# The last two eighths of the first token block normalised by GpSimd instead of VectorE

### What does this kernel compute?

```python
xn = _layernorm(x, axis=-1)                 # x: 4 x 2048 x 4096, eps 1e-5
q, k, v = xn @ Wq.T + bq, xn @ Wk.T + bk, xn @ Wv.T + bv   # 32 query, 16 key/value heads of 128
s = causal_attention(q, k, v)               # softmax(q k^T / sqrt(32)) v
base = xn @ base_W.T
w = top_2_of_8(softmax(xn @ router_W.T))    # gates, renormalised
inc = ((xn @ lora_A) * w) @ lora_B          # 8 experts of rank 16
return x + s * silu(base + inc * 2.0)
```

### Which lines change?

The first block's parts 0 to 5 stay on VectorE; parts 6 and 7 (chunks 24 to 31) go to GpSimd, with a semaphore `xn_pool` of their own, and the K projection of that block waits on it for those chunks. GpSimd starts on the same condition as VectorE, `ln_row` at 6. The counts on `xn_op` of the later blocks fall by four; their work stays as it was.

```diff
+SHARE = 6
@@ tensor_program, proj_piece
                     if tile == ("K", 0, ts) and ch % 4 == 0:
-                        E.wait_ge(sem["xn_op"], 16 * ts + 2 * (ch // 4) + 2)
+                        if ts == 0 and ch >= 4 * SHARE:
+                            E.wait_ge(sem["xn_pool"], 2 * (ch // 4 - SHARE) + 2)
+                        else:
+                            E.wait_ge(sem["xn_op"], 16 * ts + 2 * (ch // 4) + 2 - (2 * (8 - SHARE) if ts > 0 else 0))
@@ vector_program
-                for q in range(8):
+                for q in range(8 if ts > 0 else SHARE):
                     xq = xn[:, ts, 4 * q:4 * q + 4, :]
-                    n = 16 * ts + 2 * q
+                    n = 16 * ts + 2 * q - (2 * (8 - SHARE) if ts > 0 else 0)
@@ gpsimd_program
             load_x(2)
             load_x(3)
+            E.wait_ge(sem["ln_row"], 6)
+            for q in range(SHARE, 8):
+                xq = xn[:, 0, 4 * q:4 * q + 4, :]
+                nc.gpsimd.tensor_mul(xq, xq, rb.unsqueeze(1).to_broadcast([128, 4, 512])).then_inc(sem["xn_pool"], 1)
+                E.wait_ge(sem["xn_pool"], 2 * (q - SHARE) + 1)
+                nc.gpsimd.tensor_add(xq, xq, mb.unsqueeze(1).to_broadcast([128, 4, 512])).then_inc(sem["xn_pool"], 1)
```

More of the change, by code:

```diff
@@ L338, in build_program @@
         for n in (["const_in", "cast_in", "konst_set", "sq_done", "sq_used", "p32_v", "p32_s", "mean_mm",
-                   "ln_row", "ln_act", "xn_op", "lg_mm", "lg_ev", "gate_v", "gate_s", "mid_mm", "mid_done",
+                   "ln_row", "ln_act", "xn_op", "xn_pool", "lg_mm", "lg_ev", "gate_v", "gate_s", "mid_mm", "mid_done",
                    "pj_mm", "kvq_free", "s_mm", "masked", "max_done", "exp_done", "t_mm", "t_ev", "o_mm",
```

### What does the profiler show before the change?

How to read it: one execution, slowest core, us unless ns; L and a number is a source line. 1 busy time by engine, 2 the same in 40 slices (tenths; PEclk the granted TensorE clock), 3 DMA queues, 4 the chain that set the end, 5 groups by cost and what they waited for, 6 DMA issues and landing times.

```text
span 1827.4 us, 35227 instructions; the slowest of 8 cores (1810.8 to 1827.4 us)
## 1 busy us (share of the span) xinstructions
PE 1687.2 (92%) x11496; PEld 1025.4 (56%) x11696; DVE 722.5 (40%) x1655; ACT 559.6 (31%) x1072; POOL 262.5 (14%) x345
## 2 busy tenths in 40 slices
PE   2799999999999999989999899999999899998886
PEld 0244456756656566646656466655666466654565
DVE  0655324443433334333433333333333343333455
ACT  3444023333322233222332223322323232323333
POOL 3000201121111111120211211120201211121001
PEclk9999999999999999999999999999999999999998
DMA  9990548796776766694774966685857957677447
GB/s 154 170 169 4 73 66 117 103 134 83 99 91 92 102 96 91 90 134 70 109 88 71 122 90 98 87 113 85 105 79 94 124 82 104 92 91 108 77 82 105
DMA packets 429917, 180.23 MB, mean 99 GB/s; under 512 B 316464, under 2 KB 424112, under 8 KB 425392
## 3 DMA queue, kind: packets, MB, share of 16 engines
q0 software_dynamic: 116688, 85.55, 37.0%
q1 hardware_dynamic: 308960, 75.63, 28.9%
q10 hardware_dynamic: 4096, 16.79, 3.9%
HBM read 154.35 MB, written 33.55 MB: 103 GB/s over the span
## 4 chain that ended last, share of the span: by engine, by line
PE 69%; DMA 15%; DVE 6%; issue 5%; ACT 2%; SPq 2%; ACTq 0%; DVEq 0%; POOL 0%; POOLq 0%
PE pj L402 37%; PE pj L414 19%; DMA pp<-pp 14%; PE Ob L531 5%; PE S L519 5%; DVE negm L620 2%; ACT pp L741 2%; DMA xn<-xb 2%; SPq L863 1%; PE S L453 1%; DVE xn L560 1%; DVE xn L562 1%; PE pj L420 1%; DVE S L618 1%; DVE gt L648 0%
## 5 line engine op out<-in xcount | busy, mean ns | idle before, releaser
L402 PE MATMUL pj<-xn,wr 128*128 128x512 bf16 x3706 | 874.8, 385 | 22.9 <-DVE xn L562 15.5
L402 PEld LDWEIGHTS pj<-xn,wr 128*128 128x128 bf16 x3840 | 372.7, 99 | 443.4 <-issue 54.3
L741 ACT ACTIVATE pp<-S,negm 128x1024 bf16<-128x1024 f32 (+2 forms) x378 | 323.9, 858 | 653.0 <-DVE negm L624 422.1
L414 PE MATMUL pj<-wfs,xn 128*128 128x256 bf16 x4096 | 476.6, 274 | 0.9 <-DVE gt L630 0.7
L414 PEld LDWEIGHTS pj<-wfs,xn 128*128 128x128 bf16 x4096 | 399.2, 98 | 67.4 <-issue 1.8
L620 DVE TENSOR_REDUCE negm<-S 128x1 f32<-128x1024 f32 (+2 forms) x378 | 343.3, 908 | 217.4 <-PE S L519 188.5
L835 POOL DMA_DIRECT2D out<-gt x128 | 110.5, 863 | 1081.8 <-DVE gt L648 1077.5
L648 DVE SCALAR_TENSOR_TENSOR gt<-Ob,rcp,gt 128x128 f32<-128x128 f32 x256 | 89.8, 351 | 382.7 <-PE Ob L531 354.8
L531 PE MATMUL Ob<-vt,pp 128*128 128x128 bf16 x2176 | 168.9, 220 | 65.5 <-DMA pp<-pp 55.1
L531 PEld LDWEIGHTS Ob<-vt,pp 128*128 128x128 bf16 x2176 | 141.3, 98 | 118.8 <-issue 82.2
L519 PE MATMUL S<-kT,qT 128*128 128x512 bf16 (+3 forms) x577 | 151.2, 347 | 12.8 <-ACT pp L741 6.8
(11 more groups left out here) (77 smaller groups left out, 439.0 us busy)
## 6 DMA issues: line engine op xcount, KB each, us to landing
wr<-wkqv POOLq DMA_DIRECT2D x120, 256.0 KB, 7.2
xn<-xb POOLq DMA_DIRECT2D x16, 1024.0 KB, 71.5
out<-xsel ACTq DMA_DIRECT2D x128, 128.0 KB, 2.8
wfs<-wf POOLq DMA_DIRECT2D x64, 256.0 KB, 9.7
out<-gt POOLq DMA_DIRECT2D x128, 128.0 KB, 4.0
pp<-pp SPq DMA_TRANSPOSE x384, 4.0
wfs<-wkqv POOLq DMA_DIRECT2D x2, 1024.0 KB, 67.8
kT<-wkqv POOLq DMA_DIRECT2D x1, 512.0 KB, 73.4
```

The source lines that it names most:

```text
L402: m = nc.tensor.matmul(dst[:, :], w[:, 128 * ch:128 * ch + 128], xn[:, ts, ch, :], start=(k == 0 and no == 0), stop=(k == 3 and no == 7))
L414: m = nc.tensor.matmul(dst, xn[:, tb // 4, ch, 128 * (tb % 4):128 * (tb % 4) + 128], wfs[:, 256 * ch:256 * ch + 256], start=(ch == 0), sto ...
L741: nc.scalar.activation(probs(n, k0, k1), scores(n)[:, 0:k1 - k0], AF.Exp, bias=negm[:, top:top + 1], scale=1.0, accum_out=rsum[:, c + h:c ...
```

### How fast was the old version?

| | before |
|---|---|
| time, median of 3 runs | 1830.54 us (1827.11 to 1830.65) |
| the profiled execution, its own time | 1828.96 us |
| its span (slowest core, 4) | 1827.4 us |
| spans of the 8 cores | 1810.8 to 1827.4 us |
| TensorE busy | 1687.2 us, 92% |
| VectorE busy | 722.5 us, 40% |
| ScalarE busy | 559.6 us, 31% |
| GpSimd busy | 262.5 us, 14% |
| mean granted TensorE clock, core 4 | 0.984 |

### What happened to the run time?

Slower: a run takes 0.80% more time than it did.

| | before | after |
|---|---|---|
| time, median | 1830.6 us (4 runs) | 1843.37 us (1841.56 to 1849.35, 4 runs) |
| ratio after to before, 95% interval | | 1.0080 (1.0054 to 1.0106) |
| span of the profiled execution | 1827.4 us (core 4) | 1840.0 us (core 3) |
| GpSimd busy | 262.5 us | 282.6 us |
| TensorE waits for the first block's normalising (profiled cores) | 14.9 us | 27.6 us |

The changed kernel is slower by 12.8 us by the medians; the ratio, which goes by the means of the same runs, gives 14.6. In some executions of any of these kernels the cores of one die (0 to 3 or 4 to 7) run at a lower granted clock (about 0.95 in place of 0.985 in one of them) and the time is some per cent longer; ratios and ranges leave those out.

The account below looks back on a forecast made before the run. VectorE's normalising of the first block, 46.7 to 66.7 us, was taken to bound the kernel. With exclusion, 12 x 1.23 + 4 x 4.2 = 31.6 us replace 19.7, losing 12 us: 1842 us, range 1827 to 1849.

Parts of the forecast that it names:

- this stretch bounds the kernel: First block, 46.7 to 66.7 us: VectorE's normalising holds up TensorE by 15.5 us; changes there reach the end nearly whole.
- the engines exclude one another: First block's normalising: operations of both engines reading two SBUF tensors exclude one another; 12 us lost, 6 to 17; 7 to 3.
- working side by side: First block's normalising: both engines run at once, four GpSimd operations of 4.2 us end at 63.5 us, gaining about 3.
- The price of one operation on GpSimd: One of the four products moved to GpSimd in the first block: 4.2 us, between bounds of 2.8 and 5.5.
- The stretch, summed as twelve operations of 1.23 us and four of 4.2 one behind the other: First block's normalising under exclusion: 31.6 us in place of 19.7.
- The predicted loss of 12 us: First block's normalising: lost if the engines exclude one another, 6 to 17 by the bounds on GpSimd's operation.
- The prediction's way to the other side: First block: no blocking, GpSimd's product takes 2.8 us, last part ready at 61.8 us, time 1826 us; held 3 to 7.

### Why was the prediction right?

The main cause of the loss is that VectorE and GpSimd shut one another out while the operations of both read two tensors from SBUF. In the changed kernel VectorE stood still for 15.0 us behind GpSimd's four operations, 3.85 of them in a small scaling that it has to do between its parts, and saved 4.9 us by the four it gave away. The first block's normalising took 30.1 us in place of 20.0, and the kernel 12.8 us more.

- That this stretch bounds the kernel, and that what is lost in it reaches the end nearly whole, was right. TensorE's wait for VectorE in the first block grew from 14.9 to 27.6 us (the prediction read 15.5, but 0.6 of that is in the last block). On the cores where TensorE's matmuls kept their pace at the end of the stretch, the Q projection of the first block began 12.5 us later, counted from VectorE's first operation; the router's matmuls, over 100 us behind, began 10.5 us later by the median of the cores, and the whole ended 12.8 us later.
- That the engines exclude one another, held likelier than working side by side by 7 to 3, was right, and is shown. With GpSimd on tensors that nobody shares or waits for, VectorE's unchanged sixteen operations took 35.0 us in place of 20.0, and the router's matmuls began 15.9 us later than in the same kernel without that work. With VectorE's rows in PSUM, so that its operations read one tensor from SBUF, these kept an even 2.3 us beside GpSimd's even 4.05, with no wait on either side. That last run also made the input f32 and the operation slower, so it does not part the place of the second input from its type.
- The price of one operation on GpSimd, put between VectorE's f32 rate (2.8 us for 2048 elements) and twice it, at 4.2 us, was 4.05 us undisturbed. No row of GpSimd's supported that middle; that it came within 4% was luck.
- The stretch, summed as twelve operations of 1.23 us and four of 4.2 one behind the other, 31.6 us, measured 30.1. The predicted loss of 12 us and the time of 1842 us came close to 12.8 and 1843.4 partly because two errors cancelled. The stretch itself cost 10.1 us, 1.8 less than forecast. Behind VectorE's last operation TensorE needed 4.0 us to the V projection where it had needed 1.6, which the prediction did not have: GpSimd's parts come last in the K projection's order, so their matmuls were still to do. The two, 10.1 and 2.4, make up the 12.5 us on the cores where TensorE's matmuls kept their pace. On three of the eight cores they were slower there (on the profiled one the granted clock was 0.54 for 2 us, and it needed 5.6 us in place of 4.0), but on two of eight before the change as well.
- The prediction's way to the other side, that the engines do not block one another and the kernel gains up to 4.9 us, is not open with these operands. Even so it would have won less: GpSimd's four operations of 4.05 us ended 16.5 us after their start where neither engine waited, against 20.0 us for VectorE with all eight parts, so some 3.5 us by estimate from these rows.

The Trainium skill ("SBUF — State Buffer", Who interferes with whom) says that a VectorE instruction with two SBUF inputs contends with a GpSimd instruction that reads SBUF, and that one with at most one SBUF input outside the two-port modes does not. The traces agree with both halves: 4.88 us for an operation of 1.23 with both inputs in SBUF, an even 2.3 us with one of them in PSUM. The page also says that an operation of a tensor with a scalar can, where its operands allow it, enter a mode that uses two ports, and can then contend; here the scaling of 128x16 values by a constant took 4.02 us in place of 0.17 beside GpSimd.

What stays open is the scatter between cores behind the first block: from VectorE's first operation to the router's first matmul they took 144.3 to 149.6 us before and 156.7 to 158.3 after, and what makes the longer ones was not followed up. The interval of the result, 10 to 19 us, is wider than that. No run gives GpSimd a single part, or starts it behind VectorE.

### What carries over to other kernels?

Before work is shared between VectorE and GpSimd, ask of each VectorE operation how many of its inputs lie in SBUF. With two, and GpSimd's operations reading two tensors in SBUF as well, the times of the two engines add up here, and at 4.05 against 1.23 us each operation moved costs up to 2.8 us instead of saving 1.2 (10.1 us for the four of this change). One input in SBUF does not make every operation safe: the small scaling was stopped too. And the order of use counts: parts that the reader uses last leave their matmuls behind the slower engine's end, 2.4 us here. That handing over parts used earlier would avoid this is an argument, which no run here tests.

### What did the runs show of the hardware?

- A scaling of 16 f32 values in each partition, with one input in SBUF and a constant, was stopped for up to 3.85 us by GpSimd's product, while a product of 2048 elements with one input in SBUF and one in PSUM was not stopped at all.
- The blocked time stands inside the records as a long duration, and not as idle time: VectorE is recorded busy for 29.4 of the 30.1 us of the stretch, against 19.1 of 20.0 before. A record four times as long as its like is the sign to look for, and the other engine's record ends shortly before it does, by 1.08 us for an operation of 1.23 and by 0.03 for one of 0.17.
- VectorE's product of bf16 data with an f32 row in PSUM takes 2.29 us against 1.23 with the bf16 row in SBUF.
